# A four-layer image network on one core: the last convolution, run inside the next image's first attention

## The chip, the cores and the metric

One core of one Trainium2 chip runs the whole program. The metric is the device time of one launch in microseconds, lower is better. Every launch processes all 8 images.

## The reference, cut to what matters

The input is x, 8 images of 56 x 56 pixels with 256 channels, fp32. Four layers follow each other, each with a group normalisation (`_gn`, 32 groups) in front and a residual around it:

```
x = x + _L0_conv_ref(_gn(x), ...)   # regional attention, 7x7 regions of 64 tokens, 8 heads of 32
x = x + _L1_conv_ref(_gn(x), ...)   # diffusion steps with depthwise 3x3 convolutions
x = x + _L2_conv_ref(_gn(x), ...)   # window attention, 8x8 windows of 49 tokens
x = x + _L3_conv_ref(_gn(x), w)     # dense 3x3 convolution, weights are signs (-1, 0, 1)
```

In layer 0 each of the 49 regions attends to the keys of 4 chosen regions (256 keys), and of these 256 scores only the 32 largest of a row enter the softmax. A depthwise 3x3 convolution of the values (called lepe) is added. Layer 3 is a 256-to-256-channel 3x3 convolution.

## The kernel before, in words

Five instruction streams run side by side and meet in semaphores: PE (`pe_...` functions), ScalarE (`act_...`, ACT), VectorE (`dve_...`), GpSimd (`pool_...`, POOL) and SyncE (`sp_...`, which issues most DMAs). A loop over the 8 images stands in each of them, and every image goes through the same stages in the same order: load x and transpose it into channels-on-partitions (`res`), normalise it into the padded buffer `xnp`, layer 0 projection, layer 0 attention (`..._attend0`), output projection, layer 1, layer 2 projection and attention, output projection, layer 3 (`..._layer3`), store. The order inside each stream is written out by hand. There is no scheduler.

**Attention, layer 0.** The loops run over regions r = 0..48, and each region has four tiles (heads in pairs) of 128 rows x 256 keys. The streams stand like this for one region:
- VectorE (`dve_attend0.region`) takes the 32 largest scores of each row by four rounds of MAX8 (L1471) and MATCH_REPLACE8 (L1475) over the four tiles, ends with L1485 (semaphore `topped`), and inside the next regions divides the result of region r-2 (`norm`, L1492).
- ACT (`act_attend0.region`) does the exponentials of region r after `topped` (L1059 to L1061), copies transposed probabilities out of PSUM (L1065, semaphore `pt_evac`), and copies the scores of region r+2 out of PSUM (L1053, semaphore `s_copied`), which VectorE needs before it can begin region r+2.
- POOL subtracts two exponentials (L1686, semaphore `kept`), which leaves the kept probabilities.
- PE (`pe_attend0.region`): the last value product of region r-1 (L642), the output of region r-2 turned back (`turn_out`, L653, L654), the scores of region r+2 (L625), then for each tile of r a transpose of the probabilities (L635) and the value product of the tile before (L642). Behind the second transpose stand one to three taps of lepe (L661), an fp32 matmul over 448 columns each. 14 lepe results (7 rows of regions x 2 channel halves, nine taps each) come up in an image. They stand in bank 7.

Regions 1 to 48 are written as 6 laps of 8.

**Layer 3.** The normalised image is split into three bf16 parts (ACT L1043 and L1046, VectorE L1434 and L1438), so that three bf16 products with the sign weights give fp32 accuracy. PE (L917) then runs, for each of 7 chunks of 8 image rows, 54 x 2 matmuls with 128 weight columns and 448 pixel columns. VectorE adds the residual (L1445), PE turns the sum into pixels-on-partitions (L932), ACT copies it (L1227), SyncE stores it (L538). PE waits for the store before it transposes the next image's x (L1866), which VectorE copies (L1933). The next x has been loaded by SyncE (L1821) during the output projection of layer 2.

Of the kernel before, what the change touches and what calls it, by code (L numbers as in the profile page):

```python
# [36 lines left out]
VS = 4  # L37
# [3 lines left out]
SECOND_HALF = {1: range(0, 3), 2: range(3, 6), 3: range(6, 9)}  # L41
FIRST_HALF = {4: range(0, 2), 5: range(2, 4), 6: range(4, 6), 7: range(6, 8), 8: range(8, 9)}
# [58 lines left out]
def build_blocks(nc, x, w0_qkv, b0_qkv, w0_lepe, b0_lepe, w0_out, b0_out,  # L101
# [4 lines left out]
    with ExitStack() as ctx:  # L106
# [18 lines left out]
        v2_dram = dram("v2_dram", [REG2, TOK2, C])  # L125
        idx0_dram = dram("idx0_dram", [REG0, TOPK], U32)
# [8 lines left out]
        xnp = sb("xnp", [P, 2, H + 2, PW])  # L135
        vpad = sb("vpad", [P, 8296])
# [28 lines left out]
        SC = 13056  # L165
        scratch = sb("scratch", [P, SC])

        ident = mat[:, 0, :]
        lepe_b, out0_b = small[:, 0:2], small[:, 2:4]
# [4 lines left out]
        def carve(n, **shape):  # L174
# [8 lines left out]
        tok = carve(2 * 4 * C).rearrange("p (s k c) -> p s k c", s=2, k=4)  # L183
        ysum = carve(2 * 2 * CHUNK).rearrange("p (s q n) -> p s q n", s=2, q=2)
# [20 lines left out]
        sc_sb = carve(2 * TILES * KEYS0).rearrange("p (s j n) -> p s j n", s=2, j=TILES)  # L205
        top[0] = 0
# [9 lines left out]
        osb = carve(TILES * HD).rearrange("p (j d) -> p j d", j=TILES)  # L216
        assert top[0] <= base_attn - REG2 * TOPK, (top[0], base_attn)
# [11 lines left out]
        dg1 = diag_g1.rearrange("p t q n -> p (t q n)")  # L229
# [3 lines left out]
        v2g = carve(VS * 2 * 2 * C).rearrange("p (s i c n) -> p s i c n", s=VS, i=2, c=2)  # L233
# [9 lines left out]
        vp16 = vpad[:, 0:2 * PN].bitcast(BF16)  # L243
        parts = [v.rearrange("p (q y x) -> p q y x", q=2, y=H + 2) for v in
                 (vp16[:, 0:2 * PN], vp16[:, 2 * PN:4 * PN], att[:, :, :].rearrange("p a n -> p (a n)")[:, 0:PN].bitcast(BF16))]
# [74 lines left out]
        gn_coef = stage("gn_coef", LAYERS)  # L320
        xn_a = stage("xn_a", LAYERS)
        xn_v = stage("xn_v", LAYERS)
# [60 lines left out]
        lepe_mm = stage("lepe_mm", 2 * R0)  # L383
        lepe_evac = stage("lepe_evac", 2 * R0, 1)
# [28 lines left out]
        part_made = [stage(f"part_made{k}", 2) for k in range(3)]  # L413
        rest_made = stage("rest_made", 2)
        c3_mm = stage("c3_mm", CHUNKS)
        c3_added = stage("c3_added", 2 * CHUNKS, 3)
# [6 lines left out]
        y_turned = stage("y_turned", 2 * CHUNKS, 3)  # L423
        y_evac = stage("y_evac", 2 * CHUNKS, 4)
        y_out = [stage(f"y_out{s}", 16 * (4 - s), 1) for s in range(2)]
# [109 lines left out]
        def sp_store(sp, img):  # L535
            def rows(g, s):
                sp.wait_ge(*y_evac.at(img, 2 * g + 2))
                sp.dma_start(out[img, bass.ds(8 * g, 8)].rearrange("(k y) x c -> (y x) k c", k=4), tok[0:TOK, s]).then_inc(y_out[s].sem, 16)  # L538
            with sp.Fori(0, CHUNKS // 2) as i:
                rows(2 * i, 0)  # L540
                rows(2 * i + 1, 1)
            rows(CHUNKS - 1, 0)
            sp.wait_ge(*y_out[0].at(img, 64))
            sp.sem_inc(passed, 1)
            sp.wait_ge(*y_out[1].at(img, 48))
            sp.sem_inc(passed, 1)


        def pe_gn(pe, img, n):
            pe.wait_ge(*gn_ms.at(img, n + 1))  # L550
            pe.matmul(bank[:, 7, 0:4], lhsT=mat[:, 1, :], rhs=ms[:, :, :].rearrange("p q s -> p (q s)"), start=True, stop=True).then_inc(gn_grp.sem, 1)
            pe.wait_ge(*xn_a.at(img, n + 1))
            pe.wait_ge(*xn_v.at(img, n + 1))
# [66 lines left out]
        def pe_attend0(pe, img):  # L620
# [27 lines left out]
            def turn_out(r):  # L648

                pe.wait_ge(*o_norm.at(img, r + 1))  # L650
                pe.wait_ge(*lepe_evac.at(img, 2 * (r // R0) + 2))
# [4 lines left out]
            def lepe(row, a, taps, wait=True):  # L656

                if taps[0] == 0:
                    pe.wait_ge(*lepe_evac.at(img, 2 * row + a))
                for t in taps:  # L660
                    m = pe.matmul(bank[:, 7, 0:BLK[0]], lhsT=diag[:, t, a, :], rhs=region_view(VP0[:, a, t // 3:t // 3 + H, t % 3:t % 3 + W], 0, row),  # L661
                                  start=t == 0, stop=t == TAPS - 1)
                if taps[-1] == TAPS - 1:
                    m.then_inc(lepe_mm.sem, 1)

            def region(r, v, nth_next, nth, first=False, second=False, last=False, ahead=None):
# [5 lines left out]
                if not first and not second:  # L672
                    turn_out(r - 2)
                if not last:
                    pe.wait_ge(*kq_in[s].at(img, 80 * nth_next))
                    for j in range(TILES):
                        score(r + 2, s, j)
                for j in range(TILES):
                    turn(r, j)
                    if j > 0:  # L680
# [3 lines left out]
                    if j == 1 and ahead:  # L684
                        lepe(*ahead)

            def lap(i, first=False, last=False):

                for n in range(1, 2 * VS + 1):
                    if n in SECOND_HALF:  # L690
                        ahead = (i + 1, 1, SECOND_HALF[n])
                    else:
                        ahead = None if last else (i + 2, 0, FIRST_HALF[n])
                    region(2 * VS * i + n, n % VS, VS * i + n // 2 + 2, 2 * i + n // VS + 1, second=first and n == 1,
                           last=last and n >= 2 * VS - 1, ahead=ahead)
# [5 lines left out]
            lepe(0, 0, range(TAPS))  # L701
# [3 lines left out]
            lepe(0, 1, range(TAPS))  # L705
# [3 lines left out]
            region(0, 0, 2, 1, first=True, ahead=(1, 0, range(TAPS)))  # L709
            lap(0, first=True)  # L710
            with pe.Fori(1, LAPS - 1) as i:
# [3 lines left out]
            turn_out(REG0 - 2)  # L715
            pe.wait_ge(*o_evac.at(img, REG0 - 1))
            turn_out(REG0 - 1)
# [13 lines left out]
        def pe_layer1(pe, img):  # L731
# [80 lines left out]
            pe.wait_ge(*diag_made[2].at(img, 1))  # L812
            pe.sem_inc(passed, 1)
# [91 lines left out]
        def pe_layer3(pe, img):  # L905
            def chunk(g, b, first=False):

                pe.wait_ge(*c3_added.at(img, 2 * g - 2))
                n = 0
                for k in range(3):  # L910
                    if first:
                        pe.wait_ge(*part_made[k].at(img, 2))
                        pe.sem_inc(passed, 1)
                    for t in range(TAPS):
                        for q in range(2):
                            for o in range(2):
                                m = pe.matmul(bank[:, b + o, 0:CHUNK], lhsT=w3s[:, t, q, o::2],  # L917
                                              rhs=parts[k][:, q, bass.ds(8 * g + t // 3, 8), t % 3:t % 3 + W], start=n == 0, stop=n == 6 * TAPS - 1)
                            n += 1
                m.then_inc(c3_mm.sem, 1)  # L920

            def turn(g, s):

                pe.wait_ge(*c3_added.at(img, 2 * g + 2))
                pe.sem_inc(passed, 1)
                for k2 in range(2):
                    pe.wait_ge(*y_evac.at(img, 2 * g + k2 - 3))
                    pe.sem_inc(passed, 1)
                    for k in range(2):
                        for q in range(2):  # L930
                            o = (2 * k2 + k) * TOK
                            t = pe.transpose(bank[0:TOK, 4 + 2 * s + k2, k * C + q * P:k * C + (q + 1) * P], ysum[:, s, q, o:o + TOK], ident)  # L932
                    t.then_inc(y_turned.sem, 1)

            chunk(0, 0, first=True)
            with pe.Fori(0, CHUNKS // 2) as i:
                chunk(2 * i + 1, 2)
                turn(2 * i, 0)
                chunk(2 * i + 2, 0)
                turn(2 * i + 1, 1)  # L940
            turn(CHUNKS - 1, 0)


        def act_gn(act, img, n):
            act.wait_ge(*gn_var.at(img, n + 1))
            act.activation(gm[:, 2:3], gm[:, 1:2], ACT.Sqrt).then_inc(gn_sqrt.sem, 1)
            act.wait_ge(*gn_coef.at(img, n + 1))
            act.activation(xnp[:, 1, 1:H + 1, 1:W + 1], res[:, 1, :].rearrange("p (y x) -> p y x", x=W), ACT.Identity,  # L948
# [92 lines left out]
        def act_layer3(act, img):  # L1041
            for q in range(2):
                act.activation(parts[0][:, q], xnp[:, q], ACT.Copy).then_inc(part_made[0].sem, 1)  # L1043
            for q in range(2):
                act.wait_ge(*rest_made.at(img, q + 1))
                act.activation(parts[1][:, q], xnp[:, q], ACT.Copy).then_inc(part_made[1].sem, 1)  # L1046

        def act_attend0(act, img):
# [22 lines left out]
            def evac_lepe(row, a):  # L1071
                act.wait_ge(*lepe_mm.at(img, 2 * row + a + 1))
# [940 lines left out]
```

## Time and profile before

| what | value |
|---|---|
| median of 3 runs | 14832.74 us (14829.07 to 14833.12) |
| the profiled execution's own time | 14830.5 us |
| its span | 14828.8 us |
| PE, VectorE, ACT, POOL busy | 79%, 67%, 36%, 30% |

Busy shares are means over eight images of the same stages, each of which has another limit. The granted clock of PE in the profile is given as a share of 2.4 GHz: 1.00 is 2.4 GHz and 0.50 is 1.2 GHz. Durations of matmuls are modelled ends; starts of successive ones are the better measure of pace.

### The profile page before, as it was taken

What the parts mean: (1) busy time and instruction counts of PE and PEld (TensorE: products, weight loads), DVE (VectorE), ACT (ScalarE), POOL (GpSimd) and SP (SyncE); (2) the same over time, 40 slices, a digit from 0 to 9 for tenths busy, and PEclk for the clock granted to TensorE, in tenths of its full rate; (3) what the DMA queues carried; (4) which work ended last, traced back from release to release, by engine and by line L of the source; (5) the groups of instructions that cost most, each with busy time, mean ns of one, the idle gap of its engine ahead of it and who ended that gap; (6) DMA issues with size and microseconds to landing.
All of it is one profiled execution on the core that took longest, in us unless ns stands there. A gap on an engine that the chain in (4) does not pass through costs nothing. (4 is left out here: it accounts for less than half of the span.)

```text
span 14828.8 us, 269362 instructions
## 1 busy us (share of the span) xinstructions
PE 11746.7 (79%) x75424; PEld 6898.2 (47%) x75424; DVE 9892.1 (67%) x27760; ACT 5304.2 (36%) x14563; POOL 4449.5 (30%) x5717
## 2 busy tenths in 40 slices
PE   6788787887778877788777887778877788777987
PEld 3455444554445544455444554445544455444554
DVE  5977359763597636976369763697536976279762
ACT  3632236322363224632246322462224622146221
POOL 1233312333123331243312433124331243312433
PEclk8789887898878978789887998879988799887998
DMA  2100411003110032100321003210132101321013
GB/s 72 50 6 17 100 58 51 4 20 98 60 50 2 27 91 61 50 1 27 92 60 49 1 29 90 62 47 1 33 87 62 46 1 35 85 64 44 1 39 84
DMA packets 1099250, 688.39 MB, mean 46 GB/s; under 512 B 583779, under 2 KB 1041651, under 8 KB 1098355
## 3 DMA queue, kind: packets, MB, share of 16 engines
q1 hardware_dynamic: 1032818, 574.39, 14.1%
q0 software_dynamic: 65536, 103.01, 2.4%
q8 instruction: 446, 7.31, 0.2%
q14 instruction: 450, 3.68, 0.1%
HBM read 496.89 MB, written 179.85 MB: 46 GB/s over the span
## 5 line engine op out<-in xcount | busy, mean ns | idle before, releaser
L1475 DVE MATCH_REPLACE8 scratch<-scratch 128x256 f32<-128x256 f32 x6272 | 2498.2, 412 | 0.0
L1471 DVE MAX8 scratch<-scratch 128x8 f32<-128x256 f32 x6272 | 2187.1, 413 | 171.0 <-ACT scratch L1053 170.7
L1686 POOL TENSOR_TENSOR scratch<-scratch 128x256 f32<-128x256 f32 x1568 | 1138.7, 726 | 3777.1 <-ACT scratch L1061 3777.1
L635 PE MATMUL bank<-mat,scratch 128*128 128x128 f32 x3136 | 863.8, 368 | 1209.8 <-POOL scratch L1686 1068.9
L661 PE MATMUL bank<-vpad,diag 128*128 (+1 forms) x2016 | 1429.9, 866 | 7.4 <-ACT scratch L972 7.4
L1630 DVE TENSOR_TENSOR scratch<-scratch,bank 128x2240 f32<-128x2240 f32 x448 | 1112.8, 2484 | 277.6 <-ACT scratch L1172 143.9
L635 PEld LDWEIGHTS bank<-mat,scratch 128*128 128x128 f32 x3136 | 434.4, 177 | 1839.1 <-issue 1385.1
L524 POOL DMA_DIRECT2D scratch<-v_dram x2048 | 1062.3, 519 | 738.8 <-issue 378.4
L1065 ACT ACTIVATE scratch<-bank 128x256 f32<-128x256 f32 x1568 | 599.5, 382 | 1159.3 <-PE bank L635 1112.5
L1307 DVE TENSOR_SCALAR scratch<-bank,bias 128x392 f32<-128x392 f32 (+1 forms) x360 | 231.9, 652 | 998.7 <-PE bank L596 990.3
L642 PE MATMUL bank<-scratch 128*64 128x32 f32 x12544 | 815.5, 258 | 88.0 <-ACT scratch L1065 61.7
L917 PE MATMUL bank<-vpad,w3s 128*128 (+1 forms) x4032 | 800.8, 360 | 88.9 <-ACT vpad L1043 88.9
L776 PE MATMUL bank<-scratch,mat 128*128 128x448 f32 x1120 | 575.5, 597 | 344.2 <-DVE scratch L1630 275.3
L1172 ACT ACTIVATE scratch<-bank 128x448 f32<-128x448 f32 x336 | 182.9, 544 | 1844.7 <-PE bank L788 1844.7
L642 PEld LDWEIGHTS bank<-scratch 128*64 128x64 f32 x12544 | 633.2, 170 | 425.2 <-issue 298.6
L661 PEld LDWEIGHTS bank<-vpad,diag 128*128 128x128 f32 x2016 | 554.8, 297 | 496.5 <-issue 474.4
L1060 ACT ACTIVATE scratch<-scratch 128x256 f32<-128x256 f32 x1568 | 785.4, 501 | 0.0
L1061 ACT ACTIVATE scratch<-scratch 128x256 f32<-128x256 f32 x1568 | 783.0, 499 | 0.0
L1445 DVE TENSOR_TENSOR scratch<-res,bank 128x448 f32<-128x448 f32 x112 | 64.5, 618 | 1059.8 <-PE bank L917 1059.8
L1623 DVE TENSOR_TENSOR scratch<-scratch,xnp 128x1120 f32<-128x1120 f32 x224 | 425.2, 1937 | 352.9 <-ACT scratch L1176 352.9
L596 PE MATMUL bank<-xnp,w0t 128*128 (+1 forms) x1344 | 611.9, 613 | 54.2 <-ACT xnp L948 40.7
L1738 POOL TENSOR_TENSOR scratch<-scratch,att 128x448 f32<-128x448 f32 x336 | 410.7, 1222 | 747.4 <-ACT scratch L1172 726.9
(235 smaller groups left out, 23316.8 us busy)
## 6 DMA issues: line engine op xcount, KB each, us to landing
scratch<-k_dram SPq DMA_DIRECT2D x1568, 64.0 KB, 1.8
scratch<-v_dram SPq DMA_DIRECT2D x1568, 64.0 KB, 2.1
scratch<-v_dram POOLq DMA_DIRECT2D x2048, 49.0 KB, 2.3
scratch<-k_dram SPq DMA_DIRECT2D x1024, 49.0 KB, 2.1
diag_g<-k_dram SPq DMA_DIRECT2D x1024, 49.0 KB, 2.1
scratch<-in_x SPq DMA_DIRECT2D x63, 448.0 KB, 7.9
q_dram<-scratch SPq DMA_DIRECT2D x56, 448.0 KB, 2.5
k_dram<-scratch SPq DMA_DIRECT2D x56, 448.0 KB, 3.1
```

The source lines that it names most:

```text
L524: pool.dma_start(v2g[TOK2 * (t % 2):TOK2 * (t % 2) + TOK2, s, i, t // 2], v2_dram[bass.ds(ids[i * TOPK + t], 1)].rearrange("r t c -> (r t) ...
L596: mm = pe.matmul(bank[:, m, 0:n], lhsT=weight(l, q, kind, a), rhs=region_view(xnp[:, q, 1:H + 1, 1:W + 1], l, i), start=q == 0, stop=q == 1)
L635: t = pe.transpose(bank[:, 4, c * P:(c + 1) * P], ee[:, j, c * P:(c + 1) * P], ident)
L642: m = pe.matmul(bank[64 * a:64 * a + 64, 5 + s, j * HD:(j + 1) * HD], lhsT=pt[:, j % 2, c, a * 64:a * 64 + 64], rhs=vg[:, v, c, a * P + 32 ...
L661: m = pe.matmul(bank[:, 7, 0:BLK[0]], lhsT=diag[:, t, a, :], rhs=region_view(VP0[:, a, t // 3:t // 3 + H, t % 3:t % 3 + W], 0, row), start ...
L917: m = pe.matmul(bank[:, b + o, 0:CHUNK], lhsT=w3s[:, t, q, o::2], rhs=parts[k][:, q, bass.ds(8 * g + t // 3, 8), t % 3:t % 3 + W], start=n ...
L1060: act.activation(er[:, j, :], rem[:, s, j, :], ACT.Exp, bias=nmax[:, s, j:j + 1])
L1061: act.activation(ee[:, j, :], sc_sb[:, s, j, :], ACT.Exp, bias=nmax[:, s, j:j + 1]).then_inc(exped.sem, 1)
L1471: dve.max(best[:, s, j, 8 * k:8 * k + 8], src[:, j]).then_inc(step, 1)
L1475: dve.match_replace(rem[:, s, j], best[:, s, j, 8 * k:8 * k + 8], src[:, j], REMOVED).then_inc(step, 1)
L1630: m = dve.tensor_tensor(prod[p], coef[p], bank[:, p, 0:A1].unsqueeze(1).to_broadcast([P, TERMS, A1]), ALU.mult)
L1686: pool.tensor_tensor(ee[:, j, :], ee[:, j, :], er[:, j, :], ALU.subtract).then_inc(kept.sem, 1)
```

## The change

Layer 3 leaves its own stage. At the end of an image only its normalisation coefficients are computed (kept in `gc`), `res` stays where it is, and the next image begins at once: its x goes to `att` (`x_new`), is normalised from there, and is parked in DRAM (`res_dram`, 3.2 MB) until layer 0's residual needs it, when SyncE fetches it into `res`. In between, during layer 0's attention of the next image, the convolution of the image before is computed from `res` in 28 tiles of two image rows:
- ACT normalises 8 rows at a time and writes the first and second bf16 part (`act_first`, `act_second`), POOL computes the rests (`pool_rest`, `pool_third`). The first two parts are interleaved in `xflat` with a row pitch of 64, the third lies in `diag_g1` and behind `vpad`.
- PE (`pe_tile`) now has the pixels as weights (120 columns, two rows at the pitch) and the sign weights as the moving side (256 columns): 54 matmuls for a tile, plus 4 fp32 matmuls with the identity that add the residual. The result is already pixels-on-partitions.
- ACT copies it out and issues two DMAs of one image row each (`act_tile`).

A tile, and now a whole lepe result too, is a job in six pieces: three ahead of the region's first transpose, and one behind each of its first three. In each lap of 8 regions, regions 1 and 2 carry lepe, 3 to 7 a tile, 8 nothing. The last lap carries three tiles. The first image's jobs run on a `res` of zeros and write to the last image's place in the output, which is written again at the end. After the loop, `pe_last` and its partners do the 28 tiles of the last image on their own.

ACT's order also changes: the copy of region r+2's scores (which was behind each copy of probabilities, the fourth one at the start of the next region) now stands ahead of it and inside the region. PE's laps 1 to 4, a loop before, are written out. `sp_store`, `act_store` and the `..._layer3` functions are gone. Layer 2's gathered values move to `xflat`.

```diff
+LAP_TILES = 5
+PIECES = 6
+LEPE_PIECES = (range(0, 3), range(3, 5), range(5, 6), range(6, 7), range(7, 8), range(8, 9))
+        def sp_spill(sp, img):
+            sp.wait_ge(*x_evac_a.at(img, CHUNKS))
+            sp.wait_ge(*x_evac_v.at(img, CHUNKS))
+            sp.sem_inc(passed, 1)
+            for q in range(2):
+                sp.dma_start(res_dram[:, q], x_new[:, q]).then_inc(res_out.sem, 16)
+        def sp_fetch(sp, img):
+            sp.wait_ge(*res_out.at(img, 32))
+            sp.wait_ge(*side_mm.at(img, JOBS))
+            sp.sem_inc(passed, 1)
+            for q in range(2):
+                sp.dma_start(res[:, q], res_dram[:, q]).then_inc(res_in.sem, 16)
...
+                if aside:
+                    for k in range(3):
+                        aside(k)
                 for j in range(TILES):
                     turn(r, j)
+                    if j < 3 and aside:
+                        aside(3 + j)
                     if j > 0:
                         if j == 1:
                             pe.wait_ge(*v_in[v].at(img, 64 * nth))
                         values(r, s, v, j - 1)
-                    if j == 1 and ahead:
-                        lepe(*ahead)
...
-            with pe.Fori(1, LAPS - 1) as i:
+            for i in range(1, LAPS - 1):
                 lap(i)
...
+        def pe_tile(pe, img, tile, b, k, job, spans):
+            o = bank[0:TILE, b, 0:C]
+            if k == 0:
+                pe.wait_ge(*side_evac.at(img, job))
+                pe.wait_ge(*third_made.at(img, spans))
                 pe.sem_inc(passed, 1)
+            for n in range(9 * k, 9 * k + 9):
+                part, t, q = n // (2 * TAPS), n // 2 % TAPS, n % 2
+                at = bass.ds((2 * tile + t // 3) * PITCH + t % 3, TILE)
+                x = xp[:, q, at, part] if part < 2 else third[q][:, at]
+                m = pe.matmul(o, lhsT=x, rhs=w3s[:, t, q, :], start=n == 0, stop=n == 6 * TAPS - 1)
+            if k == 0:
+                for y in range(2):
+                    for q in range(2):
+                        pe.matmul(bank[PITCH * y:PITCH * y + W, b, q:C:2], lhsT=res[:, q, bass.ds((2 * tile + y) * W, W)], rhs=ident, start=False, stop=False)
+            if k == PIECES - 1:
+                m.then_inc(side_mm.sem, 1)
+        def pe_last(pe):
+            for t in range(H // 2):
+                for k in range(PIECES):
+                    pe_tile(pe, B, t, 6 + t % 2, k, max(t - 1, 0), min((2 * t + 2) // 8 + 1, SPANS))
...
+        def act_first(act, img, g):
+            act.wait_ge(*res_done.at(img, 0))
+            act.wait_ge(*third_made.at(img, g))
+            act.wait_ge(*edges_made.at(img, 1))
+            act.sem_inc(passed, 1)
+            act.activation(xrest, res[:, :, bass.ds(g * CHUNK, CHUNK)].rearrange("p q (y x) -> p q y x", x=W), ACT.Identity, bias=gc[:, 1:2], scale=gc[:, 0:1])
+            act.drain()
+            act.activation(xp_rows(g, 0), xrest, ACT.Copy).then_inc(first_made.sem, 1)
+        def act_second(act, img, g):
+            act.wait_ge(*rest_made.at(img, g + 1))
+            act.activation(xp_rows(g, 1), xrest, ACT.Copy).then_inc(second_made.sem, 1)
+        def act_tile(act, img, of, i, t, b, job):
+            s = t % 2
+            act.wait_ge(*side_mm.at(img, job + 1))
+            act.wait_ge(*y_out[s].at(img, 32 * ((3 - s) * i + t // 2)))
+            act.activation(tok[s][0:TILE], bank[0:TILE, b, 0:C], ACT.Copy).then_inc(side_evac.sem, 1)
+            act.wait_ge(*side_evac.at(img, job + 1))
+            act.sem_inc(passed, 1)
+            for y in range(2):
+                act.dma_start(out[of, bass.ds(2 * (LAP_TILES * i + t) + y, 1)].rearrange("y x c -> (y x) c"), tok[s][PITCH * y:PITCH * y + W]).then_inc(y_out[s].sem, 16)
...
                 if not first:
                     evac(r - 1, TILES - 1)
-                    if not before_last:
-                        copy(r + 1, 1 - s, TILES - 1)
-                if not first and not second:
-                    out_evac(r - 2)
                 for j in range(TILES):
                     exps(r, s, j)
+                    if j == 0 and not first and not second:
+                        out_evac(r - 2)
+                    if j == 0 and aside:
+                        aside()
                     if j > 0:
-                        evac(r, j - 1)
                         if not last:
                             copy(r + 2, s, j - 1)
+                        evac(r, j - 1)
+                if not last:
+                    copy(r + 2, s, TILES - 1)
...
+        def pool_rest(pool, img, g):
+            pool.wait_ge(*first_made.at(img, g + 1))
+            pool.tensor_tensor(xrest, xrest, xp_rows(g, 0), ALU.subtract).then_inc(rest_made.sem, 1)
+        def pool_third(pool, img, g):
+            pool.wait_ge(*second_made.at(img, g + 1))
+            for q in range(2):
+                m = pool.tensor_tensor(part_rows(third[q], g), xrest[:, q], xp_rows(g, 1)[:, q], ALU.subtract)
+            m.then_inc(third_made.sem, 1)
```

The order of PE's instructions in one region, before, behind the scores of region r+2: the transpose of two tiles (L635), a value product (L642), the taps (L661). ISA rows are waits and semaphore operations.

```order
L633 ISA
L635 MATMUL bank<-mat,scratch 128x128 x2
L630 ISA
L631 ISA
L635 MATMUL bank<-mat,scratch 128x128 x2
L682 ISA
L642 MATMUL bank<-scratch 64x32 x4
L659 ISA
L661 ISA
L661 MATMUL bank<-vpad,diag 128x448
```

The same place after, in a region that carries a tile, again behind the scores (transposes are now L661, the convolution L955, the residual's identity matmuls L959; the third part reads diag_g and vpad in turn).

```order
L948 REGISTER_ALU
L955 MATMUL bank<-w3s,xnp 120x256 x9
L959 MATMUL bank<-mat,res 56x128 x4
L955 MATMUL bank<-w3s,xnp 120x256 x18
L659 REGISTER_ALU
L661 MATMUL bank<-mat,scratch 128x128 x2
L955 MATMUL bank<-w3s,xnp 120x256 x9
L661 MATMUL bank<-mat,scratch 128x128 x2
L955 MATMUL bank<-w3s,diag_g 120x256
L955 MATMUL bank<-w3s,vpad 120x256
```

27 of a tile's 54 matmuls and the residual's four now stand between the scores and the first transpose; the rest stands in nines behind the transposes.

ACT at the start of a region, before: the last probabilities copied (L1065), the last scores copied (L1053), the output copied (L1069), then exponentials (L1059 to L1061).

```order
L1065 ACTIVATE scratch<-bank 128x256
L1052 REGISTER_ALU
L1053 ACTIVATE scratch<-bank 128x256
L1068 ISA
L1069 ACTIVATE att<-bank 128x2x64
L1059 ACTIVATE scratch<-scratch 128x32
L1060 ACTIVATE scratch<-scratch 128x256
L1061 ACTIVATE scratch<-scratch 128x256
L1059 ACTIVATE scratch<-scratch 128x32
```

After, in a region behind one with a tile (probabilities L1129, exponentials L1123 to L1125, output L1133, the tile's copy L1089 and its two DMAs L1093).

```order
L1129 ACTIVATE scratch<-bank 128x256
L1123 ACTIVATE scratch<-scratch 128x32
L1124 ACTIVATE scratch<-scratch 128x256
L1125 ACTIVATE scratch<-scratch 128x256
L1132 REGISTER_ALU
L1133 ACTIVATE att<-bank 128x2x64
L1088 ISA
L1089 ACTIVATE scratch<-bank 120x256
L1093 ISA
L1093 DMA out_x<-scratch 56x256
L1093 ISA
L1093 DMA out_x<-scratch 56x256
```

The output's copy now stands behind the first tile's exponentials, and the side job's copy and stores behind it, ahead of the second tile's exponentials.

ACT between two tiles' exponentials, before.

```order
L1061 ACTIVATE scratch<-scratch 128x256
L1065 ACTIVATE scratch<-bank 128x256
L1052 REGISTER_ALU
L1053 ACTIVATE scratch<-bank 128x256
```

And after (scores L1117).

```order
L1125 ACTIVATE scratch<-scratch 128x256
L1116 REGISTER_ALU
L1117 ACTIVATE scratch<-bank 128x256
L1129 ACTIVATE scratch<-bank 128x256
L1123 ACTIVATE scratch<-scratch 128x32
```

The scores' copy has moved ahead of the probabilities' copy.

## Rows read from the trace of the kernel before

**Rows 1.** the page: span and the busy time of PE
```profile
span 14828.8 us, 269362 instructions
...
PE 11746.7 (79%) x75424; PEld 6898.2 (47%) x75424; DVE 9892.1 (67%) x27760; ACT 5304.2 (36%) x14563; POOL 4449.5 (30%) x5717
```

**Rows 2.** busy time by stretch: attention, second layer, last convolution (columns in its first row)
```profile
core 0: us, PE busy (x) PEld busy (x) DVE busy (x) ACT busy (x) POOL busy (x), PEclk, DMA share, GB/s
2100.00:2650.00 550.00, 396.52 (x2958) 224.14 (x2958) 548.85 (x2361) 338.84 (x1162) 133.62 (x184) 0.72 0.16 47
2850.00:3200.00 350.00, 324.56 (x1601) 208.45 (x1600) 296.40 (x266) 79.06 (x152) 177.22 (x158) 0.98 0.00 1
...
1800.00:1900.00 100.00, 100.00 (x541) 52.98 (x539) 5.16 (x10) 4.83 (x9) 0.00 (x0) 1.00 0.06 19
```

**Rows 3.** VectorE's last row of each attention region, first image
```profile
L1485 DVE TENSOR_SCALAR scratch<-scratch x48: 147/156/169, 247.1 to 810.5; 128x4 f32<-128x4 f32 x48
```

**Rows 4.** waits in one attention, who for whom: us, times, longest
```profile
PE bank L635 <- POOL scratch L1686: 123.9, 76, 3.9
...
DVE scratch L1471 <- ACT scratch L1053: 1.1, 3, 0.5
```

**Rows 5.** timeline, VectorE's coefficient at image 1's end: start us, us
```profile
1759.53 0.21 DVE L1266 TENSOR_SCALAR gm<-gm 128x1 f32<-128x1 f32 x1
```

**Rows 6.** timeline, end of the last convolution into the next image
```profile
1900.01 13.96 PE L917 MATMUL bank<-vpad,w3s 128*128 x72
1913.80 7.06 PE L917 MATMUL bank<-att,w3s 128*128 x36
...
1930.99 0.62 DVE L1933 COPY res<-bank 128x448 f32<-128x448 f32 x1 [8.87 <-PE bank L1866]
```

**Rows 7.** timeline, the same VectorE row in the last image
```profile
14660.04 0.21 DVE L1266 TENSOR_SCALAR gm<-gm 128x1 f32<-128x1 f32 x1
```

**Rows 8.** timeline of PE at a region's end in attention
```profile
2304.05 0.44 PE L635 MATMUL bank<-mat,scratch 128*128 128x128 f32 x2
2304.41 0.97 PE L642 MATMUL bank<-scratch 128*64 128x32 f32 x16
2305.43 0.48 PE L653 MATMUL bank<-att,mat 128*128 x2
2305.75 0.39 PE L654 MATMUL bank<-mat,scratch 128*128 128x128 f32 x2
2306.07 0.75 PE L625 MATMUL bank<-scratch 32*64 32x256 f32 x16
```

**Rows 9.** weight loads in the convolution; short fp32 matmuls with 128-column weights
```profile
L917 PEld LDWEIGHTS bank<-vpad,w3s 128*128 128x128 bf16 x319 | 31.0, 97 | 29.3
...
1962.83 1.88 PE L567 MATMUL bank<-scratch,w0t 128*128 128x49 f32 x16
```

**Rows 10.** two microseconds around a fall of the granted clock
```profile
2295.00:2296.00 1.00, 0.00 (x0) 0.00 (x0) 1.00 (x5) 1.00 (x5) 0.73 (x1) 1.00 0.41 128
...
2302.00:2303.00 1.00, 1.00 (x2) 0.23 (x1) 1.00 (x4) 0.00 (x0) 0.00 (x0) 0.50 0.00 0
```

**Rows 11.** timeline of ACT: one tile's step in attention, and a full-width pass
```profile
2106.46 0.38 ACT L1065 ACTIVATE scratch<-bank 128x256 f32<-128x256 f32 x1 [0.55 <-PE bank L635]
...
2108.11 0.37 ACT L1065 ACTIVATE scratch<-bank 128x256 f32<-128x256 f32 x1
...
1769.68 3.01 ACT L1046 ACTIVATE vpad<-xnp 128x3364 bf16<-128x3364 f32 x1 [0.86 <-DVEq L1435]
```

**Rows 12.** the group of POOL's 448-element subtractions, whole kernel
```profile
L1738 POOL TENSOR_TENSOR scratch<-scratch,att 128x448 f32<-128x448 f32 x336 | 410.7, 1222 | 747.4 <-ACT scratch L1172 726.9 <-issue 20.5
```

**Rows 13.** issue of the load of x, and its landing
```profile
1731.77 5.12 SPq L1821 DMA_DIRECT2D scratch<-in_x  x7
...
scratch<-in_x SPq DMA_DIRECT2D x7, 448.0 KB, 7.7
```

More of the change, by code:

```diff
@@ L654, in turn_out, with lepe, region @@
                 pe.matmul(bank[:, 4, 2 * P:3 * P], lhsT=osb[:, :, :].rearrange("p j d -> p (j d)"), rhs=ident, start=False, stop=True).then_inc(o_turned.sem, 1)
[L656 to L660, printed above, removed]
+            def lepe(job, row, a, k):
+                if k == 0 and job > 0:
+                    pe.wait_ge(*side_evac.at(img, job))
+                    pe.sem_inc(passed, 1)
+                for t in LEPE_PIECES[k]:
                     m = pe.matmul(bank[:, 7, 0:BLK[0]], lhsT=diag[:, t, a, :], rhs=region_view(VP0[:, a, t // 3:t // 3 + H, t % 3:t % 3 + W], 0, row),
                                   start=t == 0, stop=t == TAPS - 1)
-                if taps[-1] == TAPS - 1:
-                    m.then_inc(lepe_mm.sem, 1)
-            def region(r, v, nth_next, nth, first=False, second=False, last=False, ahead=None):
+                if k == PIECES - 1:
+                    m.then_inc(side_mm.sem, 1)
+            def region(r, v, nth_next, nth, first=False, second=False, last=False, done=2, aside=None):
                 s = v % 2
@@ L683, in region, with aside @@
                         values(r, s, v, j - 1)
-                    if j == 1 and ahead:
-                        lepe(*ahead)
             def lap(i, first=False, last=False):
+                def aside(n):
+                    job = 2 + (2 + LAP_TILES) * i + n - 1
+                    if n <= 2:
+                        return lambda k: lepe(job, i + 1, n - 1, k)
+                    if n <= 2 + LAP_TILES and not (last and n > 5):
+                        t = n - 3
+                        return lambda k: pe_tile(pe, img, LAP_TILES * i + t, 7, k, job, SPANS if last else i + (2 if t < 3 else 3))
+                    return None
                 for n in range(1, 2 * VS + 1):
[L690 to L693, printed above, removed]
+                    done = 2 if first and n <= 3 else 7 * i - 3 if n <= 3 else 7 * i + 4
                     region(2 * VS * i + n, n % VS, VS * i + n // 2 + 2, 2 * i + n // VS + 1, second=first and n == 1,
-                           last=last and n >= 2 * VS - 1, ahead=ahead)
+                           last=last and n >= 2 * VS - 1, done=done, aside=aside(n))
             pe.wait_ge(*diag_made[0].at(img, 1))
@@ L700, in pe_attend0 @@
             pe.sem_inc(passed, 1)
[L701 removed]
+            for k in range(PIECES):
+                lepe(0, 0, 0, k)
             pe.wait_ge(*kq_in[0].at(img, 80))
@@ L704, in pe_attend0 @@
                 score(0, 0, j)
-            lepe(0, 1, range(TAPS))
+            for k in range(PIECES):
+                lepe(1, 0, 1, k)
             pe.wait_ge(*kq_in[1].at(img, 80))
@@ L708, in pe_attend0 @@
                 score(1, 1, j)
-            region(0, 0, 2, 1, first=True, ahead=(1, 0, range(TAPS)))
+            region(0, 0, 2, 1, first=True)
             lap(0, first=True)
-            with pe.Fori(1, LAPS - 1) as i:
+            for i in range(1, LAPS - 1):
                 lap(i)
@@ L903, in pe_attend2 @@
             back(NP2 - 1, 1)
[L905 to L924, printed above, removed]
-                pe.sem_inc(passed, 1)
[L926 to L941, printed above, removed]
@@ L1682, in pool_attend0, with region @@
         def pool_attend0(pool, img):
-            with pool.Fori(0, REG0) as r:
+            def region(r):
                 for j in range(TILES):
```

260 lines of the change are left out of this document (155 added, 105 removed).

## The prediction

> **What bounds the kernel now.** I read the page first for the size of the problem: a span of 14828.8 us with PE busy 79% [rows 1]. That is a mean over stages that differ, so the second view is the busy time by stretch [rows 2]. The reader is to see three kinds of stage. In layer 0's attention VectorE is busy 548.85 of 550 us, while PE is busy only 396.52 and runs at a granted clock of 0.72. In layer 1 PE is busy 324.56 of 350 us at 0.98. In the last convolution PE is busy 100 of 100 us at 1.00 and VectorE does nothing to speak of (5.16 us). So the kernel holds one stage bound by VectorE and one bound by PE alone, and the change lays one on the other.
>
> The third view is the pace of the attention. VectorE's last row of a region stands from 247.1 to 810.5 us, 48 times [rows 3], so a region takes (810.5 - 247.1) / 47 = 11.99 us, and that is VectorE's own work: in one whole attention it waits for copied scores 3 times, 1.1 us in all [rows 4]. The same view has PE waiting 123.9 us for POOL's subtractions, that is for VectorE at one remove.
>
> **The stage that goes.** The end of image 1 is read in the timeline. VectorE computes the last normalisation's coefficient at 1759.53 [rows 5]. Then come the bf16 parts and the convolution, and VectorE copies the next image's first x at 1930.99 [rows 6]. In the changed kernel a copy of the coefficient, two drains and PE's transposes lie between them. PE needs no more than the variance, which is there before the coefficient, and the x it needs: SyncE issues that load from 1731.77 in 5.12 us and its DMAs land some 7.7 us after issue, so it is there at about 1731.8 + 5.1 + 7.7 = 1745 [rows 13]. The first x transposes took 1.8 us before VectorE could start. I take 1760.8 for VectorE's start, so a boundary loses 1931.0 - 1760.8 = 170.2 us. There are 7 boundaries between images: **-1191 us**.
>
> **The last image.** Here the convolution stays exposed, in its new form. Its coefficient is there at 14660.25, with copy and drains at 14660.8 [rows 7]. Nothing can be converted ahead. ACT's pass takes 3.01 us for 3364 elements [rows 11], 0.9 ns each, so 0.8 us for 896 of them. POOL takes 1.22 us for 448 [rows 12], so 2.4 us for 896. The chain to the first 8 rows: memsets of two tails and the edges (at most 4.7 us, an estimate at 1 ns an element and a fixed part), two ACT passes 1.9, POOL 2.4, ACT 0.9, POOL 2.4: 12.3 us. Later rows take 7.6 us for each four tiles and hide. Then 28 tiles.
>
> **A tile's price on PE.** 54 bf16 matmuls with 256 moving columns. The trace shows them at 448 columns: 72 start in 1913.80 - 1900.01 = 13.79 us, 191.5 ns each [rows 6], where 448 columns at 2.4 GHz are 186.7, so 4.8 ns lie on top. For 256 columns: 106.7 + 4.8 = 111.5 ns, if the weight loads hide. A load of 128 bf16 columns takes 97 ns [rows 9], less than that, but not by much. The bound from above is fp32 matmuls of 49 columns with 128 weight columns, where the load is the longer part: 16 in 1.88 us, 117 ns [rows 9]. I take 117, nearer to the safe side: 54 x 0.117 = 6.3 us. The four fp32 identity matmuls of 128 columns come at 0.21 us each from L653 and L654 (0.32 us and less by starts for a two-pass one, with hand-over) [rows 8]: 0.85. A tile is **7.2 us** at 2.4 GHz (6.9 at 111.5 ns, 7.9 at 130 ns).
>
> The tail is then 14660.8 + 12.3 + 28 x 7.2 + 3 for the first tiles at half clock + 3.5 for the last copy and store = 14881, where the span before ended at 14828.8: **+52 us**.
>
> **What the attention pays.** PE's own work in a region at full clock, by the starts in the timeline [rows 8]: a transpose pair 0.36, four of them 1.44; value products 1.02 for two tiles, 2.04 for four; turning the output 0.64; scores 0.75: 4.87 us. With a tile 4.87 + 7.2 = 12.07 us; with a lepe result (nine taps of 448 x 4 / 2.4 = 747 ns, an estimate from its four fp32 passes) 4.87 + 6.7 = 11.6. Against VectorE's 11.99 that is a dead heat. What the tile regions are over, 0.08 us and about 0.1 of added waits at pieces, gives 28 x 0.18 = 5 us an image.
>
> Is PE's latency covered? VectorE may start region r+2 only when its scores are copied, and it has region r+1 in between. From the end of region r: the side job's copy on ACT lets PE begin the pieces after about 2.4 us, pieces 0 to 2 take 4.0, then two transposes, two pieces of 1.05 and a value product take 3.4 to the third transpose, and ACT's last copies 0.8 more plus one set of exponentials: 11 to 11.7 us, against 11.99. It fits, without any to spare; here the scores' copy that now stands ahead of the probabilities' copy is worth about one ACT pass (0.28 us). When it no longer fits, the scores are late next, and VectorE waits for them.
>
> ACT has room. One tile's step (two copies and the exponentials) is 2108.11 - 2106.46 = 1.65 us [rows 11], four are 6.6, the output 0.3. To that come the side copy 0.4, its own wait 0.2 and two DMA issues, at most 0.73 each by SyncE's seven in 5.12 us [rows 13]: 9.0. Normalising 8 rows adds 1.9 after region 1 of a lap, the second part 0.9 after region 3: 10.9 at most, under 11.99. Behind a waiting ACT stand the exponentials and so POOL and PE. POOL's 2.4 us pieces fall while PE is in pieces 0 to 2 (needed until about 6 us into the region), so they cost nothing; were PE there early, each would cost up to 1 us, 10 an image.
>
> **The clock.** The tile regions fill PE, and where PE is full the clock is granted (0.98 and 1.00 in the PE stages) [rows 2]. Region 8 of a lap has no side job and is half idle. The trace shows what follows an idle stretch: PE does nothing in 2295 to 2296 and later runs at 0.50 although busy 1.00 [rows 10]. The same after region 8 slows the first 3 to 6 us of the next work, worth 1.5 to 3 us, of which PE's slack there (11.6 against 11.99) takes little. 5 laps x 1.6 = 8 us. Start of the attention, where the first conversions stand ahead of region 0: 1 to 3 us, I take 1. Sum: 5 + 8 + 1 = **14 us an image, +112 us**.
>
> **At nothing:** the parking of x and its return, 3.2 MB each like the load of x, which lands in 13 us: the first lies beside normalisation and projection, the second is issued when region 45's job is done, some 36 us ahead of its use. If those covers were gone, up to 26 us an image. The written-out laps are only code. SyncE's gathers are not moved past anything new.
>
> **Sum**, against the profiled span: 14828.8 - 1191 + 52 + 112 = 13802. The median stands 3.9 us above this span (14832.74): **13,806 us**.
>
> **Rivals.**
> 1. *PE becomes the attention's bound.* For it: 12.07 against 11.99 has no margin, and each conv matmul that takes 13 ns more (130 ns) makes a tile region 12.8. With hand-over waits of 0.5 us in the 28 tile regions and 3 us for each of 5 cold stretches: 28 x 1.3 + 15 + 2 = 53 us an image; 14828.8 - 1191 + 72 + 424 + 3.9 = 14,138. Against it: the pieces fill exactly PE's waits for POOL. I give 13,950 to 14,400.
> 2. *The attention swallows all.* At 111.5 ns a tile region is 11.8 us and nothing grows: 14828.8 - 1191 + 43 + 8 x 1 + 3.9 = 13,693. For it: PE's 123.9 us of waits and the clock of 0.72, which would rise.
> 3. *The weight loads don't hide* (slower than before). Each matmul now has new weights, and only 256 columns to hide them behind instead of 448. If a load and a matmul ran one after the other, 111.5 + 97 = 208.5 ns: a tile 12.1 us, a region 17.0 plus waits 0.3, growth 28 x 5.3 + 9 = 157 us an image, and the tail 28 x 4.9 = 137 more: 14828.8 - 1191 + 52 + 137 + 8 x 157 + 3.9 = 15,087. It decides from where 252 tiles (9 times 28) cost 1191 - 52 = 1139 us beyond what is hidden, 4.5 us each, a matmul every 0.2 us. Against it: 97 ns loads lie fully inside 191.5 ns matmuls in the same row group [rows 6, 9]. The Trainium skill ("TensorE: Matmul & The Clock Gate", Part 3, The mechanism) says from traces that a weight load overlaps a running matmul only when its row group differs, which speaks for this rival; the trace here disagrees with it. A PE at half clock throughout would end here too; full PE stages speak against it.
> 4. *The next image waits at the boundary* (x or parking late): at most 13 us each, 8 x 13 = 104 on top: 13,910.
>
> **How the numbers follow.** The forecast (13,720 to 13,950, with rival 4 in it) has 0.58, rival 1 0.27, rival 2 0.07, rival 3 0.04, and 0.04 lies between 14,400 and no change. A measurement of this kernel can tell some 0.2%, 30 us. The range runs from rival 2's figure to the middle of rival 1: 13,690 to 14,250. The likeliest one's own is 13,720 to 13,950. Faster has 0.95, same 0.01, slower 0.04.
>
> **What would show it.** Right: VectorE's copies of the next x begin some 1 to 2 us after the last coefficient; regions stay within 11.9 to 12.3 us and VectorE's busy share in the attention above 0.95; PE's is above 0.9 with a granted clock above 0.9, but for region 8 of a lap and what follows it; conv matmuls start 112 to 117 ns apart; the tail after the last coefficient is about 220 us. Wrong: VectorE waiting for ACT's copies of scores by 0.5 us and more in each tile region (rival 1), conv matmuls 200 ns apart (rival 3), a gap in front of the x transposes (rival 4). Wrong in size would be 14 us an image, made of differences of numbers that nearly cancel: 1% of PE's work per region is 0.12 us, 5 us an image, 40 us in all.

## The result and the profile after

| | before | after |
|---|---|---|
| median, same chip | 14832.93 us (14829.07 to 14842.16, 4 runs) | 13837.38 us (13830.68 to 13875.51, 4 runs) |
| the profiled execution: time, span | 14830.5, 14828.8 us | 13840.94, 13839.3 us |

The ratio is 0.9333, with a 95% interval from 0.9322 to 0.9344: the change takes 6.7% off. The forecast was 13,806 us, 31 us (0.2%) too low. That closeness is partly luck, since errors of both signs stand in the sum, as the accounting below shows.

The page of the kernel after: span, busy time, PE and its granted clock in 40 slices, and VectorE's group of first passes (busy us, mean ns | idle before them, and who ended it).

```profile
span 13839.3 us, 284546 instructions
...
PE 11401.5 (82%) x84552; PEld 7463.7 (54%) x84552; DVE 9723.4 (70%) x27618; ACT 5360.1 (39%) x14852; POOL 4738.2 (34%) x5984
...
PEclk9989789897899989999799997989978898798988
...
L1521 DVE MAX8 scratch<-scratch 128x8 f32<-128x256 f32 x6272 | 2189.9, 414 | 333.5 <-ACT scratch L1117 331.7
```

Against [rows 1], PE's busy time falls only from 11746.7 to 11401.5 us while the span falls by 989.5: the convolution is still computed, but most of it now lies where PE had been waiting. The row to keep in mind is L1521, VectorE's first pass over a tile's scores. Its idle time, ended by ACT's copies of scores, is 331.7 us in the whole kernel. The same group before (L1471, waiting for L1053) had 170.7. These 161 us, 20 an image, are nearly all that the attention grew by.

A stretch of 530 us inside the second image's attention after (columns in the first row); the first row of [rows 2] is the stretch of 550 us to compare it with.

```profile
core 0: us, PE busy (x) PEld busy (x) DVE busy (x) ACT busy (x) POOL busy (x), PEclk, DMA share, GB/s
1950.00:2480.00 530.00, 467.33 (x4373) 335.49 (x4373) 505.40 (x2169) 335.69 (x1124) 145.29 (x189) 0.92 0.19 54
```

PE is busy 0.88 of the stretch instead of 0.72, and the clock that it is granted is 0.92 instead of 0.72. VectorE is busy 0.954 instead of 0.998. The waits of this stretch, who for whom (us, times, longest):

```profile
DVE scratch L1521 <- ACT scratch L1117: 26.3, 8, 4.9
PE bank L661 <- POOL scratch L1739: 26.2, 34, 2.7
```

This answers to [rows 4]. PE's wait for POOL, 123.9 us before, is down to 26.2: the pieces fill it. For VectorE [rows 4] leave out one wait of 5.0 us at the third region: the second image's whole attention (2074 to 2650) has 4 waits before, 6.1 us in all, and after (1935 to 2534) it has 8, 26.3 us.

**Where the time went.** These are distances between rows of VectorE in the two timelines (the last row of a region, L1485 before and L1535 after; the coefficient, L1266 before and L1333 after):

| stretch | before | after | difference | all | forecast |
|---|---|---|---|---|---|
| start to the first such row of image 1 | 235.5 | 243.2 | +7.7 | +8 | 0 |
| attention, first to last region, mean of 8 | 574.7 | 596.3 | +21.5 | +172 | +112 |
| last region to the coefficient, mean of 8 | 952.1 | 946.4 | -5.8 | -46 | 0 |
| coefficient to the next image's first region, mean of 7 | 315.7 | 149.6 | -166.1 | -1162 | -1191 |
| last coefficient to the end of the span | 168.7 | 207.9 | +39 | +39 | +52 |

Before rounding the sum is -989.5, which is 13839.3 less 14828.8.

### The profile page after: what moved, and what is told of

Read it like the earlier page. It is cut to its first block and busy times, and to the rows that moved or that the text cites. A ratio compares the mean times of both kernels' runs of the same rounds, so it can differ in the third digit from the quotient of the medians.

```text
span 13839.3 us, 284546 instructions
## 1 busy us (share of the span) xinstructions
PE 11401.5 (82%) x84552; PEld 7463.7 (54%) x84552; DVE 9723.4 (70%) x27618; ACT 5360.1 (39%) x14852; POOL 4738.2 (34%) x5984
## 5 line engine op out<-in xcount | busy, mean ns | idle before, releaser
L1521 DVE MAX8 scratch<-scratch 128x8 f32<-128x256 f32 x6272 | 2189.9, 414 | 333.5 <-ACT scratch L1117 331.7
L545 POOL DMA_DIRECT2D xnp<-v_dram x2048 | 1062.5, 519 | 743.9 <-issue 348.3
L955 PE MATMUL bank<-w3s,xnp 128*120 128x256 bf16 x9072 | 1128.9, 275 | 154.1 <-ACT diag_g L1089 58.6
L955 PEld LDWEIGHTS bank<-w3s,xnp 128*120 128x120 bf16 x9072 | 985.4, 135 | 294.6 <-issue 294.6
L661 PE MATMUL bank<-mat,scratch 128*128 128x128 f32 x3136 | 710.7, 312 | 438.1 <-POOL scratch L1739 423.6
L1129 ACT ACTIVATE scratch<-bank 128x256 f32<-128x256 f32 x1568 | 596.6, 381 | 1119.6 <-PE bank L661 1068.4
L688 PE MATMUL bank<-vpad,diag 128*128 128x448 f32 x2016 | 992.3, 629 | 24.2 <-ACT att L1137 17.3
L668 PE MATMUL bank<-scratch 128*64 128x32 f32 x12544 | 739.6, 242 | 150.0 <-ACT scratch L1129 122.2
L668 PEld LDWEIGHTS bank<-scratch 128*64 128x64 f32 x12544 | 562.5, 152 | 529.3 <-issue 299.1
L1124 ACT ACTIVATE scratch<-scratch 128x256 f32<-128x256 f32 x1568 | 780.7, 498 | 0.0
L1125 ACT ACTIVATE scratch<-scratch 128x256 f32<-128x256 f32 x1568 | 779.8, 497 | 0.0
L1123 ACT ACTIVATE scratch<-scratch 128x32 f32<-128x32 f32 x1568 | 498.2, 318 | 570.5 <-issue 255.8
L661 PEld LDWEIGHTS bank<-mat,scratch 128*128 128x128 f32 x3136 | 365.2, 150 | 636.9 <-POOL scratch L1739 257.4
L1732 POOL COPY vpad<-scratch 128x392 f32 (+1 forms) x240 | 127.2, 562 | 1655.0 <-DVE scratch L1379 1655.0
```

The source lines that it names most:

```text
L545: pool.dma_start(v2g[TOK2 * (t % 2):TOK2 * (t % 2) + TOK2, s, i, t // 2], v2_dram[bass.ds(ids[i * TOPK + t], 1)].rearrange("r t c -> (r t) ...
L661: t = pe.transpose(bank[:, 4, c * P:(c + 1) * P], ee[:, j, c * P:(c + 1) * P], ident)
L668: m = pe.matmul(bank[64 * a:64 * a + 64, 5 + s, j * HD:(j + 1) * HD], lhsT=pt[:, j % 2, c, a * 64:a * 64 + 64], rhs=vg[:, v, c, a * P + 32 ...
L955: m = pe.matmul(o, lhsT=x, rhs=w3s[:, t, q, :], start=n == 0, stop=n == 6 * TAPS - 1)
L1124: act.activation(er[:, j, :], rem[:, s, j, :], ACT.Exp, bias=nmax[:, s, j:j + 1])
L1125: act.activation(ee[:, j, :], sc_sb[:, s, j, :], ACT.Exp, bias=nmax[:, s, j:j + 1]).then_inc(exped.sem, 1)
```

## The experiments: none were run, and what takes their place

No variant of the kernel was run on the chip, so the causes below rest on the two traces alone. The after trace holds one comparison that comes near an experiment, because the kernel itself leaves out one part of its work in the last lap of every attention. (Images are counted from 1, regions and the six laps of an attention from 0: the last lap is lap 5.) The growth per image is localised first, then that comparison is read.

**Where in the attention the 21.5 us stand.** Regions 3 to 7 of a lap, the ones with a tile, take 11.85 to 11.9 us from one L1535 row to the next, just the pace VectorE works at when it never waits. The excess stands in single waits. Image 1's first regions after, VectorE's last row of a region and the waits between them:

```profile
243.18 0.17 DVE L1535 TENSOR_SCALAR scratch<-scratch 128x4 f32<-128x4 f32 x1
...
260.25 1.41 DVE L1521 MAX8 scratch<-scratch 128x8 f32<-128x256 f32 x4 [4.91 <-ACT scratch L1117]
272.04 0.16 DVE L1535 TENSOR_SCALAR scratch<-scratch 128x4 f32<-128x4 f32 x1
273.71 1.41 DVE L1521 MAX8 scratch<-scratch 128x8 f32<-128x256 f32 x4 [1.51 <-ACT scratch L1117]
285.51 0.16 DVE L1535 TENSOR_SCALAR scratch<-scratch 128x4 f32<-128x4 f32 x1
290.11 1.41 DVE L1521 MAX8 scratch<-scratch 128x8 f32<-128x256 f32 x4 [4.44 <-ACT scratch L1117]
```

The first wait was there before too (that region took 16.7 us, now 17.3). The other two are new. After them come regions without a wait, until one wait of about 4 us in each of the next four laps, and none in the last. In image 1 that is 0.6 + 1.6 + 4.5 + 4 x 3.9 = 22 us; the mean of the eight images is 21.5.

**Lap 1 against the last lap (image 1).** In both, PE comes from a half-idle region 8 and runs six lepe taps, twelve matmuls, at a reduced clock. Windows of three regions each, first in lap 1, then in the last lap: the region with no side job, the one after it, and the next.

```profile
349.30:361.20 11.90, 7.30 (x72) 4.84 (x78) 11.90 (x53) 7.33 (x26) 2.91 (x4) 0.72 0.21 60
361.20:373.00 11.80, 11.53 (x66) 5.38 (x50) 11.80 (x52) 7.31 (x25) 2.90 (x4) 0.85 0.18 51
373.00:384.90 11.90, 9.91 (x51) 5.28 (x48) 11.90 (x53) 5.23 (x14) 3.19 (x3) 0.71 0.18 50
745.10:757.00 11.90, 7.29 (x72) 4.86 (x79) 11.90 (x53) 7.33 (x26) 2.90 (x4) 0.72 0.21 61
757.00:768.90 11.90, 11.63 (x66) 5.41 (x50) 11.90 (x53) 6.82 (x25) 2.91 (x4) 0.85 0.17 50
768.90:780.70 11.80, 11.05 (x77) 5.67 (x74) 11.80 (x53) 7.47 (x26) 2.92 (x4) 1.00 0.18 51
```

The first two windows are twins: PE busy 7.30 and 7.29 at 0.72, then 11.53 and 11.63 at 0.85. The third parts them, at 0.71 against 1.00. What happened between is in the timeline. ACT's, at the end of lap 1's region 1:

```profile
371.98 0.40 ACT L1117 ACTIVATE scratch<-bank 128x256 f32<-128x256 f32 x1
372.24 1.15 ACT L1075 ACTIVATE scratch<-res,gc 128x896 f32 x1
373.59 1.27 ACT L1077 ACTIVATE xnp<-scratch 128x896 f32 x1 [0.20 <-issue]
374.73 0.35 ACT L1129 ACTIVATE scratch<-bank 128x256 f32<-128x256 f32 x1
```

L1075 and L1077 are `act_first`, the conversion of the next eight rows. The last lap has none, and its copy of probabilities L1129 follows the scores' copy after 0.51 us. PE's timeline, lap 1:

```profile
375.13 0.65 PE L668 MATMUL bank<-scratch 128*64 128x32 f32 x8 [1.92 <-ACT scratch L1129]
...
376.86 1.16 PE L651 MATMUL bank<-scratch 32*64 32x256 f32 x16
378.10 6.68 PE L688 MATMUL bank<-vpad,diag 128*128 128x448 f32 x12
384.62 0.38 PE L661 MATMUL bank<-mat,scratch 128*128 128x128 f32 x2
```

And the last lap:

```profile
768.65 0.98 PE L668 MATMUL bank<-scratch 128*64 128x32 f32 x16
...
770.20 0.69 PE L651 MATMUL bank<-scratch 32*64 32x256 f32 x16
771.25 4.96 PE L688 MATMUL bank<-vpad,diag 128*128 128x448 f32 x12 [0.37 <-ACT att L1137]
776.05 0.38 PE L661 MATMUL bank<-mat,scratch 128*128 128x128 f32 x2
```

In lap 1 PE stands idle 1.92 us for L1129, queued behind the 2.4 us of passes. Then its clock is 0.50 (the stretch 376 to 381, against 1.00 in 770 to 776 of the last lap) and everything behind takes longer: scores 1.16 for 0.69, taps 6.68 for 4.96. The region's first transpose comes at 384.62, 11.6 us after that region's start on VectorE (373.0), where the last lap has 7.2 (776.05 less 768.9).

**How late is too late.** VectorE began its waiting regions at 273.71, 290.11 and 389.13, the region's first transpose on PE having started at 269.20, 285.60 and 384.62: 4.51 us ahead of it each time. The other waits of over 1 us in the eight attentions show the same, 4.49 to 4.51 us, but for the one at each attention's third region, which has 4.8. So the price of a late transpose can be read at once. In the last lap VectorE could have begun at 776.05 + 4.5 = 780.6 and its own work ended at 780.7: slack 0.1 us. In a tile region, PE's timeline reads:

```profile
2020.65 1.17 PE L955 MATMUL bank<-w3s,xnp 128*120 128x256 bf16 x9 [1.08 <-ACT scratch L1089]
...
2022.33 2.18 PE L955 MATMUL bank<-w3s,xnp 128*120 128x256 bf16 x18
2024.35 0.38 PE L661 MATMUL bank<-mat,scratch 128*128 128x128 f32 x2
```

The 4.5 us hold here too: the last copy of scores begins 3.96 us after the first transpose in each of the three regions (388.58 less 384.62, 780.01 less 776.05, 2028.31 less 2024.35). VectorE could go on at 2024.35 + 4.5 = 2028.9 and was free at about 2030.4: slack 1.5 us. It is the lepe regions, not the tile regions, that have no margin.

**The same wait with the clock kept.** In image 5, lap 4, the same conversion passes stand at the same place. The region behind region 8 is at 0.84 as in the other laps. The window of the region after that, and PE's rows in it:

```profile
7441.90:7453.90 12.00, 9.46 (x62) 4.83 (x60) 11.94 (x52) 7.66 (x22) 3.45 (x5) 1.00 0.18 51
```

```profile
7444.72 0.43 PE L668 MATMUL bank<-scratch 128*64 128x32 f32 x8 [1.90 <-ACT scratch L1129]
...
7446.95 4.95 PE L688 MATMUL bank<-vpad,diag 128*128 128x448 f32 x12 [0.54 <-ACT att L1137]
7451.74 0.38 PE L661 MATMUL bank<-mat,scratch 128*128 128x128 f32 x2
```

PE waits as long, 1.90 us, but the clock stays at 1.00, and VectorE's wait behind it is 1.78 us. Lap 1 of image 1 isn't its nearest twin, because PE comes to its wait 0.75 us earlier in the region there (the wait ends 2.1 us after the region's start on VectorE, here 2.8). Lap 2 of image 1 is: the wait ends after 2.8 us, lasts 1.90, the clock falls, and VectorE waits 3.75 us. So of 3.75 us, some 1.8 are the passes in ACT's queue and some 2.0 the slower clock.

The same holds over all eight images. In laps 1 to 4, 32 in all, PE always waits 1.9 us at this place. In 6 of them the clock stays at 1.00, and VectorE waits 1.76 to 1.78 us; in 26 it falls to 0.50, and VectorE waits 3.75 to 4.74 us. In the 8 last laps, which have no passes and no such gap, the clock stays at 1.00 and VectorE doesn't wait. The split of the price is thus measured. That the gap lets the clock fall is not shown by a run: the fall comes only where the gap is, but in 6 laps the gap alone wasn't enough.

**What stays open.** A version with `act_first` moved to behind region 3, where the tile regions have 1.5 us of slack, and one with region 8 filled with matmuls that nobody needs, would tell the two parts apart in time. Neither was run. VectorE's waits in laps 1 to 4 sum to 117 us over the eight images. The first version might take away up to that, and would risk waits in the region that it moves to, whose slack of 1.5 us is less than the 2.4 us of passes; this is an estimate and no result.

## Why the prediction was right where it was, and where it missed

**The stage that goes** (forecast -1191, measured -1162). The mechanism held: VectorE copies the next x 5.5 us after the coefficient, where [rows 5, 6] have 171.5 us. But the forecast had 1.3 us. VectorE and PE around the boundary after image 1:

```profile
1784.32 0.38 PE L574 MATMUL bank<-ms,mat 128*128 128x4 f32 x2 [3.89 <-DVEq L1318]
...
1786.38 0.21 DVE L1333 TENSOR_SCALAR gm<-gm 128x1 f32<-128x1 f32 x1
...
1790.07 8.63 PE L1965 MATMUL bank<-mat,scratch 112*128 112x112 f32 x56 [5.36 <-issue]
...
1791.87 0.62 DVE L2031 COPY att<-bank 128x448 f32<-128x448 f32 x1 [5.03 <-PE bank L1965]
```

The step that failed is "PE needs no more than the variance, which is there before the coefficient, and the x it needs". Both were there, and PE still stood idle 5.36 us with "issue" as the cause: nothing that the profile shows. All seven boundaries have it, 4.9 to 5.4 us. It is about 4.1 us beyond the forecast at each, 29 in all. It lies where PE's stream jumps back to the start of its loop over the images. The DMA view of 1784 to 1790.1 has packets on the queues that the profile calls instruction:

```profile
q14 instruction: 4, 0.03, 2.0%
q8 instruction: 1, 0.02, 1.5%
```

Each of the seven gaps has five such packets, where a stretch of 5.4 us has 0.4 on average (1119 in the whole span). So instructions are being fetched in just these gaps, and waiting for them is a cause that fits. That PE's idle time is this wait is not shown, since no row says for which engine the packets are. The Trainium skill ("Advanced Engine Details and Errata", ISA Cache) gives a cache of 128 KB on TensorE, with 256 instructions to 16 KB; an image has some 10,000 matmuls. No run here shows whether a refill of that cache is what is paid. Before, [rows 6] had the same transposes behind a wait for the store, which would have hidden such a gap.

**The last image** (forecast +52, measured +39). The chain to the first tile and, later, the start of a tile in mid-tail:

```profile
13631.86 1.65 POOL L2074 MEMSET vpad<- 128x1856 f32 x1 [35.69 <-DVEq L1337]
...
13639.45 0.29 POOL L1770 MEMSET xnp<- 128x116 f32 x1 [4.06 <-issue]
...
13640.67 1.13 ACT L1075 ACTIVATE scratch<-res,gc 128x896 f32<-128x896 f32 x1 [9.62 <-POOLq L1772]
...
13648.41 2.15 PE L955 MATMUL bank<-w3s,xnp 128*120 128x256 bf16 x9 [18.77 <-POOL vpad L1783]
```

```profile
13703.50 1.15 PE L955 MATMUL bank<-w3s,xnp 128*120 128x256 bf16 x9
...
13704.58 0.66 PE L959 MATMUL bank<-mat,res 128*56 128x128 f32 x8
...
13705.17 3.16 PE L955 MATMUL bank<-w3s,xnp 128*120 128x256 bf16 x27
```

Two sizes were off, in opposite directions. The first tile starts 17.1 us after the coefficient's row, where the forecast has 0.8 for its copy and drains and 12.3 for the chain; 4.06 of that is again "issue", now on POOL, with no instruction packet inside it. And a tile costs less: the 54 matmuls take 54 x 0.109 = 5.9 us and the four identity ones 0.59 (13705.17 less 13704.58, forecast 0.85). With the hand-overs a tile starts every 6.63 us in the tail, against 7.2. Twenty-eight tiles give back 16 us, the chain takes 4.

**A tile's price on PE.** The third part's matmuls stand singly in the profile:

```profile
13701.54 0.27 PE L955 MATMUL bank<-w3s,diag_g 128*120 128x256 bf16 x1
13701.54 0.13 PEld L955 LDWEIGHTS bank<-w3s,vpad 128*120 128x120 bf16 x1
13701.65 0.27 PE L955 MATMUL bank<-w3s,vpad 128*120 128x256 bf16 x1
...
13703.40 0.27 PE L955 MATMUL bank<-w3s,vpad 128*120 128x256 bf16 x1
```

The first and the last shown have 16 others between them, so 17 intervals take 1.86 us: starts are 109 ns apart, 106.7 ns for 256 columns at 2.4 GHz and some 2.5 on top. Of its two bounds for this the forecast took 117; the lower one, 111.5, was nearer. The lower price is part of why rival 1 didn't come.

**What the attention pays** (forecast +14 an image, measured +21.5). "A dead heat" of 12.07 against 11.99 was not what happened: tile regions cost nothing, so the 5 us an image for them were never paid. Both figures were off. 11.99 is the mean of a whole attention, with its waits; in both traces VectorE's own pace is 11.85. And PE's 4.87 with the measured 6.63 for a tile is 11.5, well under it. The clock term (8 us an image) named a real cost at the wrong place. "The same after region 8 slows the first 3 to 6 us of the next work" is right as a fact (0.72, then 0.85 in the windows), but the last lap has it and VectorE doesn't wait there: in half-idle region 8 PE gets ahead, with the scores of the next region begun 0.4 us before VectorE's region (756.61 against 757.0) where it is otherwise 1.3 behind (770.20 against 768.9). That pays for the slow taps. The step that failed is the one on ACT: "10.9 at most, under 11.99" counted ACT's busy time in a region and found room, while what matters is what stands in its queue at that moment. Behind the two passes stood one copy of probabilities, behind that PE's last value product and the next scores. In laps 1 to 4 this cost 4 x 3.9 = 15.6 us in image 1, where the forecast has 8 for the clock and nothing for the passes. The start was forecast at 1 us and cost 6.7: 0.6 and 1.6 in the first two waits, and 4.5 for lap 0, whose conversion stands behind region 1 as in the others.

**At nothing.** The parking and the fetch of x cost no wait that shows, [rows 13]'s cover held. Not foreseen at all are +7.7 us at the start and -5.8 us an image in the stretch from the last region to the coefficient. The first lies in VectorE's setup, ahead of the first image; one row before, then two after:

```profile
68.92 0.17 DVE L1530 TENSOR_SCALAR bns<-bns 128x6 f32<-128x6 f32 x1 [0.22 <-issue]
```

```profile
71.24 5.29 DVE L2013 MEMSET res<- 128x6272 f32 x1 [1.25 <-issue]
76.75 0.17 DVE L1583 TENSOR_SCALAR bns<-bns 128x6 f32<-128x6 f32 x1 [0.22 <-issue]
```

The same instruction comes 7.8 us later, and the first copy of x 8.0 us later (99.46 against 91.42). Between them stand the zeros written to `res` for the first image's jobs, 5.29 us with 1.25 idle ahead of them, and a clearing of xnp that is longer by 0.6. It is work that the change itself adds. The 5.8 us an image lie almost all in layer 1: from its coefficient row to the next one VectorE has 547.3 us before and 541.7 after in the mean, with the same loops but for their buffers. The cause of that was not found. Without these 46 us the time would have been near 13,883.

**The rivals.** PE as the bound of the attention (13,950 to 14,400): no, by tile regions of 11.85 to 11.9 us. The attention swallows all (13,693): no, by 21.5 us an image. Unhidden weight loads (15,087): no, by starts 109 ns apart, where the load's row alone is 130. Here too the trace disagrees with the line of the Trainium skill ("TensorE: Matmul & The Clock Gate", Part 3, The mechanism) by which a weight load overlaps a running matmul only in another row group: these are in the same one, with new weights for each matmul. It agrees with the sentence of the same section that a load into the background weight buffer is pulled ahead of running matmuls. A wait at the boundary (13,910) did appear, smaller and not for x or for parking. Of the signs that were named for being right, these came out otherwise: the copy of the next x 5.5 us after the coefficient (1 to 2), matmul starts 109 ns apart (112 to 117), a tail of 208 us (220), and PE busy 0.88 of the attention (above 0.9).

**The sum of the misses** against the forecast: boundary +29, attention +60, start +8, tail -13, last region to coefficient -46. Before rounding that is +37 in the span (13839.3 less 13802); the median shows 31. Positive misses of 97 us and negative ones of 59 nearly cancelled, and the 46 us among the latter were no part of the reasoning: that much of the closeness is luck.

## What to carry to other kernels

When work is put into another stage, an engine's busy share says whether there is room, but its queue says what it costs: ask for each long instruction on ACT or POOL which short one stands behind it and who waits for that, and how much slack the stage has just there. Look for the distance from a late event to the wait that it causes (here first transpose to VectorE's start, 4.5 us in lepe regions and in tile regions); with it the slack of each kind of region can be read before moving anything, and here it was 1.5 us in tile regions and 0.1 in lepe regions. A boundary that was covered by a wait may hide a fixed cost that appears once the wait is gone.

## What was not expected of the hardware

- A loop's jump back over all of an image's instructions stands beside 4.9 to 5.4 us without any work on PE, with nothing waited for in the profile and five packets on the instruction queues in each of the seven gaps. POOL shows 4.06 us without work ahead of the tail, with no such packet in it. The cause of both is open.
- A gap of 1.9 us on PE was followed by the clock at 0.50 in 26 laps and by 1.00 in 6. The same instructions then took 6.68 and 4.95 us in the two laps shown.
- 120-column weight loads with rows of 133 to 135 ns in the mean are hidden behind matmuls that start 109 ns apart, so the rows of successive loads overlap one another.
